# First attention of a two-layer block: projection and heads in one block, with held value weights and later jobs between the first maxima

## The diff under test

The two blocks become one. Only the four jobs of the keys and the first query block, the spread of key head 0 and the spread of the first queries stand before the first maxima; the six other jobs, the values, and the key spreads 1 to 3 are placed after given items of the lead, and spreads 4 to 7 at the second step of every other unit. The copy of the spread keys keeps four heads in place of eight. Jobs use the two score slots and a two-deep copy in place of three banks. VectorE and GpSimd clear the zero-padded key tiles and the value tile during the first load. The values are computed transposed, with their weights held and 512 tokens moving (12 matmuls in place of 48), copied by ScalarE, and turned by eight transposes; ScalarE also takes every spread key copy whole, where VectorE took one half.

```diff
...
-def first_load(nc, chip, x, ident, others):
+def first_load(nc, chip, x, ident, others, att):
...
+        @block.gpsimd
+        def _(pool):
+            att.clear_rest(pool)
         @block.vector
         def _(dve):
+            att.clear_some(dve)
...
+    KREPS = 4
+    def __init__(self, nc, chip, ctx, wq, wk, wv, wo, rep_q, rep_k, lanes):
...
-        self.krep = chip.sb("a_krep", [P, KV_HEADS, T], F32R, ctx)
+        self.krep = chip.sb("a_krep", [P, self.KREPS, T], F32R, ctx)
...
+    def clear_some(self, dve):
+        self.nc.vector.memset(self.kk[0][:].bitcast(mybir.dt.uint32), 0).then_inc(self.zeroed, 1)
+    def clear_rest(self, pool):
+        self.nc.gpsimd.memset(self.vall[:], 0.0).then_inc(self.weights.v_zeroed, 1)
+        self.nc.gpsimd.memset(self.kk[1][:].bitcast(mybir.dt.uint32), 0).then_inc(self.zeroed, 1)
+        pool.wait_ge(self.weights.v_zeroed, 1)
+        self.nc.gpsimd.memset(self.vall[:, :, :, DH:DH + 1], 1.0).then_inc(self.zeroed, 1)
...
-def attention0_project(nc, chip, att):
...
     ps = chip.ps
     UNITS, STEPS = KV_HEADS * NH, NJ
     LEAD = 10
+    KREPS = att.KREPS
+    REP_STEP = 1
     SLOTS, LAG = 4, 2
     SCALE = float(DH) ** -0.5
     BLOCKS = GQ * NJ
...
+        weights = att.weights
+        wd, wvp, rk_r, lane = weights.wd, weights.wv, weights.rk_r, weights.lane
+        hi = chip.sb("ap_hi", [P, 2, HALF], F32R, ctx)
...
+        vT = probs[0:KV_HEADS * DH, SLOTS - 1, 0:2, :]
...
+        JOBS = [(t, half) for t in (4, 0, 1, 2, 3) for half in range(NH)]
+        AT_Q, AT_V, AT_V_TURNED = 0, 2, 6
+        AT_KEYS, AT_JOB = {4: 1, 12: 2, 18: 3}, {8: 4, 10: 5, 14: 6, 16: 7, 20: 8, 22: 9}
         s_place = {}
         s_last = [0, 0]
+        s_job = [0, 0]
         def s_take(key):
             n = len(s_place)
-            s_place[key] = n, n % 2, s_last[n % 2]
+            s_place[key] = n, n % 2, s_last[n % 2], s_job[n % 2]
             s_last[n % 2] = n + 1
+            s_job[n % 2] = key[1] + 1 if key[0] == "job" else 0
+        for k in range(2 * NH):
+            s_take(("job", k))
+        s_take(("rep", 0))
         s_take(("qa", 0))
-        s_take(("qa", 1))
+        for i in range(max(AT_JOB) + 1):
+            if i == AT_Q:
+                s_take(("qa", 1))
+            if i == AT_V:
+                s_take(("v", 0))
+            if i == AT_V_TURNED:
+                s_take(("v turned", 0))
+            if i in AT_KEYS:
+                s_take(("rep", AT_KEYS[i]))
+            if i in AT_JOB:
+                s_take(("job", AT_JOB[i]))
         s_take(("qb", 0))
         for u in range(UNITS):
             for kt in range(STEPS):
+                if kt == REP_STEP and u % NH == 0 and KREPS <= u // NH + 3 < KV_HEADS:
+                    s_take(("rep", u // NH + 3))
...
-                n, slot, before = s_place[key]
+                n, slot, before, job = s_place[key]
                 if before:
                     pe.wait_ge(score_free, before)
+                if job:
+                    pe.wait_ge(job_done, job)
                 return SCORE_BANKS[slot]
...
+            def job(k):
+                t, half = JOBS[k]
+                cols = slice(half * HALF, (half + 1) * HALF)
+                three_parts(ps[:, s_bank(("job", k)), :], nc,
+                            lambda k: wd[0][:, k, t, :, :], lambda k: wd[1][:, k, t, :, :],
+                            lambda k: chip.h_hi[:, k, cols], lambda k: chip.h_lo[:, k, cols],
+                            range(NC)).then_inc(score_full, 1)
+            def values_weights():
+                bank = s_bank(("v", 0))
+                for half in range(NH):
+                    cols = slice(half * HALF, (half + 1) * HALF)
+                    last = three_parts(ps[0:KV_HEADS * DH, bank + half, :], nc,
+                                       lambda k: wvp[0][:, k, :], lambda k: wvp[1][:, k, :],
+                                       lambda k: chip.h_hi[:, k, cols], lambda k: chip.h_lo[:, k, cols], range(NC))
+                last.then_inc(score_full, 1)
+            def values_turned():
+                bank, width = s_bank(("v turned", 0)), KV_HEADS * DH
+                pe.wait_ge(score_free, s_place["v", 0][0] + 1)
+                for j in range(NJ):
+                    last = nc.tensor.transpose(ps[:, bank, j * width:(j + 1) * width],
+                                               vT[:, j // 4, (j % 4) * P:(j % 4 + 1) * P],
+                                               chip.ident[0:width, 0:width])
+                last.then_inc(score_full, 1)
+            def keys(g):
+                bank = s_bank(("rep", g))
+                if g == 0:
+                    pe.wait_ge(weights.r_ready, 1)
+                    pe.wait_ge(job_done, NH)
+                for half in range(NH):
+                    last = nc.tensor.matmul(ps[:, bank + half, :], rk_r[:, g, :],
+                                            qT[:, 4, half * HALF:(half + 1) * HALF], start=True, stop=True)
+                last.then_inc(score_full, 1)
             def spread_q(u):
                 g, qh = group_of(u)
+                pe.wait_ge(job_done, NH + (g // 2) * NH + qh + 1)
...
+            pe.wait_ge(weights.w_split, 1)
+            for k in range(2 * NH):
+                job(k)
+            keys(0)
+            spread_q(0)
+            for i, x in enumerate(lead_blocks):
+                max_blocks(x)
+                if i == AT_Q:
+                    spread_q(1)
+                if i == AT_V:
+                    values_weights()
+                if i == AT_V_TURNED:
+                    values_turned()
+                if i in AT_KEYS:
+                    keys(AT_KEYS[i])
+                if i in AT_JOB:
+                    job(AT_JOB[i])
...
-            spread_q(0)
-            spread_q(1)
-            for x in lead_blocks:
-                max_blocks(x)
...
+                    if kt == REP_STEP and ("rep", u // NH + 3) in s_place and u % NH == 0 and u // NH + 3 >= KREPS:
+                        keys(u // NH + 3)
...
+            def keep_hi(k):
+                n, slot, _, _ = s_place["job", k]
+                act.wait_ge(score_full, n + 1)
+                if k >= 2:
+                    act.wait_ge(job_done, k - 1)
+                nc.scalar.activation(hi[:, k % 2, :], ps[:, SCORE_BANKS[slot], :], ACT.Copy).then_inc(score_free, 1)
+            def keep_keys(g):
+                n, slot, _, _ = s_place["rep", g]
+                act.wait_ge(score_full, n + 1)
+                if g >= KREPS:
+                    act.wait_ge(att.kk_done, (g - KREPS + 1) * GQ)
+                bank = SCORE_BANKS[slot]
+                nc.scalar.activation(krep[:, g % KREPS, :].rearrange("p (h n) -> p h n", h=NH), ps[:, bank:bank + NH, :],
+                                     ACT.Identity, bias=lane[:, 1:2]).then_inc(score_free, 1)
+            def keep_v():
+                n, slot, _, _ = s_place["v", 0]
+                act.wait_ge(score_full, n + 1)
+                bank = SCORE_BANKS[slot]
+                nc.scalar.activation(vT, ps[0:KV_HEADS * DH, bank:bank + NH, :], ACT.Copy).then_inc(score_free, 1)
+            def keep_v_turned():
+                n, slot, _, _ = s_place["v turned", 0]
+                act.wait_ge(score_full, n + 1)
+                nc.scalar.activation(vall[:, :, :, 0:DH].rearrange("p g j d -> p j g d"),
+                                     ps[:, SCORE_BANKS[slot], :].rearrange("p (j g d) -> p j g d", j=NJ, g=KV_HEADS),
+                                     ACT.Copy).then_inc(score_free, 1)
...
+            for k in range(2 * NH):
+                keep_hi(k)
+            keep_keys(0)
             keep_q(qa, "qa", 0)
-            keep_q(qa, "qa", 1)
+            for i in range(max(AT_JOB) + 1):
+                if i == AT_Q:
+                    keep_q(qa, "qa", 1)
+                if i == AT_V:
+                    keep_v()
+                if i == AT_V_TURNED:
+                    keep_v_turned()
+                if i in AT_KEYS:
+                    keep_keys(AT_KEYS[i])
+                if i in AT_JOB:
+                    keep_hi(AT_JOB[i])
...
+                    if kt == REP_STEP and ("rep", u // NH + 3) in s_place and u % NH == 0 and u // NH + 3 >= KREPS:
+                        keep_keys(u // NH + 3)
...
+            def join(k):
+                t, half = JOBS[k]
+                dve.wait_ge(score_free, s_place["job", k][0] + 1)
+                nc.vector.scalar_tensor_tensor(qT[:, t, half * HALF:(half + 1) * HALF],
+                                               hi[:, k % 2, :].bitcast(F32), lane[:, 0:1],
+                                               ps[:, SCORE_BANKS[s_place["job", k][1]], :],
+                                               ALU.mult, ALU.add).then_inc(job_done, 1)
...
-            for x in lead_blocks:
+            for k in range(2 * NH):
+                join(k)
+            for i, x in enumerate(lead_blocks):
                 find_max(x)
+                if i in AT_JOB:
```

(47 more changed lines are left out.)

## The computation

```python
q = (X @ Wq).reshape(B, S, 32, 8).transpose(0, 2, 1, 3)
k = (X @ Wk).reshape(B, S, 8, 8).transpose(0, 2, 1, 3)
v = (X @ Wv).reshape(B, S, 8, 8).transpose(0, 2, 1, 3)
k = jnp.repeat(k, 4, axis=1)
v = jnp.repeat(v, 4, axis=1)
scores = jnp.einsum('bhqd,bhkd->bhqk', q, k) / np.sqrt(8)
weights = jax.nn.softmax(scores, axis=-1)
out = jnp.einsum('bhqk,bhkd->bhqd', weights, v)
return out.transpose(0, 2, 1, 3).reshape(B, S, 256) @ Wo
```

## Baseline

| what | value |
|---|---|
| time, median of 3 | 1237.6 us (1235.33 to 1238.98) |
| profiled execution | 1228.85 us, span 1227.1 us |
| mean granted TensorE clock | 0.971 |
| TensorE busy, share of the span | 1149.1 us, 94% |
| VectorE busy | 825.1 us, 67% |
| ScalarE busy | 616.5 us, 50% |
| GpSimd busy | 218.2 us, 18% |
| 100 to 200 us: TensorE, VectorE, ScalarE, granted clock | 98.27, 77.08, 63.56 us, 1.00 |

### One profiled run, no edit

The page is one execution under the profiler, slowest core; times in us unless marked ns, Lnnn a source line. Parts: engine busy times, 40 slices in busy tenths (PEclk is TensorE's granted clock), DMA queues, the critical chain, the costliest instruction groups (busy, mean ns, idle before and its releaser), DMA issues. The chain is left out here.

```text
span 1227.1 us, 15332 instructions
## 1 busy us (share of the span) xinstructions
PE 1149.1 (94%) x5504; PEld 790.4 (64%) x5504; DVE 825.1 (67%) x1167; ACT 616.5 (50%) x854; POOL 218.2 (18%) x166
## 2 busy tenths in 40 slices
PE   7869999999999999979999989999999878899997
PEld 6635545455455544447788768787878756788885
DVE  5577777777777776156666676464746647677776
ACT  3406666666666666641222255453635325566663
POOL 3400101010110100024354100000000035444440
PEclk8859999999999999988999999999999999999999
DMA  3000000000000000032423010000000011754542
GB/s 131 1 0 1 1 1 1 1 1 1 1 1 1 2 1 1 1 104 80 138 93 136 0 31 18 0 17 1 4 0 0 1 40 33 188 153 140 140 125 69
DMA packets 27624, 50.73 MB, mean 41 GB/s; under 512 B 7184, under 2 KB 14096, under 8 KB 27568
## 3 DMA queue, kind: packets, MB, share of 16 engines
q1 hardware_dynamic: 27568, 49.99, 13.8%
HBM read 48.61 MB, written 1.38 MB: 41 GB/s over the span
## 5 line engine op out<-in xcount | busy, mean ns | idle before, releaser
L720 DVE TENSOR_REDUCE ac_mxp<-ps 128x2 f32<-128x1024 f32 (+1 forms) x337 | 316.5, 965 | 94.2 <-PE ps L610 94.1
L704 ACT ACTIVATE ac_p<-ps 128x1024 f32<-128x1024 f32 x256 | 248.3, 1022 | 116.8 <-PE ps L619 116.5
L610 PE MATMUL ps<-a_kk,ac_qa 128*128 128x512 f32 x512 | 197.3, 447 | 19.3 <-DVE ac_mxp L720 18.7
L610 PEld LDWEIGHTS ps<-a_kk,ac_qa 128*128 128x128 f32 x512 | 93.1, 199 | 123.5 <-DVE ac_mxp L720 97.2
L619 PE MATMUL ps<-ac_qb,a_kk 128*128 128x512 f32 x512 | 160.7, 397 | 0.2 <-ACT ac_qb L679 0.2
L1192 ACT ACTIVATE e_a<-ps 128x512 f32<-128x512 f32 x102 | 61.1, 599 | 155.6 <-PE ps L320 154.8
L633 PE MATMUL ps<-ac_p,a_vall 128*32 128x512 f32 x1024 | 136.0, 604 | 0.0
L1106 DVE TENSOR_TENSOR e_hl<-e_hf,e_hh 128x512 fp32r<-128x512 f32 x96 | 101.0, 1092 | 41.5 <-ACT e_hh L1211 40.9
L619 PEld LDWEIGHTS ps<-ac_qb,a_kk 128*128 128x128 f32 x512 | 95.0, 189 | 27.6 <-ACT ac_p L704 9.0
L320 PE MATMUL ps<-h_hi,e_wh 128*128 128x512 f32 x272 | 108.0, 397 | 0.0
L320 PE MATMUL ps<-h_lo,e_wh 128*128 128x512 f32 x272 | 107.6, 395 | 0.0
(11 more groups left out here) (263 smaller groups left out, 1819.8 us busy)
## 6 DMA issues: line engine op xcount, KB each, us to landing
e_cwb<-e_cwd SPq DMA_DIRECT2D x64, 256.0 KB, 3.8
e_raw<-in_experts SPq DMA_DIRECT2D x34, 256.0 KB, 2.6
e_cwb<-e_cwd SPq DMA_DIRECT2D x16, 512.0 KB
e_raw<-in_experts SPq DMA_DIRECT2D x17, 384.0 KB, 3.2
mo_w<-in_wmod SPq DMA_DIRECT2D x2, 1536.0 KB, 8.5
x_tok<-in_x SPq DMA_DIRECT2D x2, 512.0 KB, 4.6
out_x<-s_o SPq DMA_DIRECT2D x2, 512.0 KB, 3.2
ap_rk<-in_rep_k SPq DMA_DIRECT2D x1, 512.0 KB, 8.5
```

Of the source, the lines that this page charges most:

```text
L610: last = nc.tensor.matmul(ps[:, bank + i, :], qa[:, u % 2, j * P:(j + 1) * P], kk[g % 2][:, h, half * HALF:(half + 1) * HALF], start=True, ...
L704: nc.scalar.activation(probs[:, step % SLOTS, h:h + 2, :], ps[:, bank:bank + 2, :], ACT.Exp, scale=SCALE).then_inc(score_free, 1)
L720: nc.vector.tensor_reduce(flat[:, p:p + size], ps[:, bank:bank + size, :], AX.X, ALU.max)\
```

## Expected

Bound before the lead by a chain (ten jobs, values, key spreads, block change, first spread queries), in it by VectorE alternating with TensorE. Lead's earlier end -9.5 us, late spreads +4.5, sum -5: 1232.5 us, range 1224 to 1241.

## Measured

The edit saved 1.3% of the run time.

The changed kernel takes 1216.63 us (median of 5, 1213.65 to 1224.3) where the kernel before takes 1235.33 (1230.52 to 1238.98): a ratio of 0.987, 95% interval 0.984 to 0.9901. That is faster, and by more than the range given. The profiled execution of the changed kernel took 1224.3 us, the longest of its five, with a span of 1222.5 us and a mean granted clock of 0.976; its stages behind the attention, which the change doesn't touch, took 721.3 us where they took 714.2 in the profile before. So the stretch that the change touches is read by itself.

What follows compares the result with a forecast made beforehand.

Steps and rivals of the forecast that it cites:

- The start of the lead: Ahead of the first maximum: only four jobs, a join, one key spread and copies remain, so it comes some 20 us earlier.
- The lead: Reductions with the moved work: 39 us at full clock, 55 at half, 46 taken, ending at about 82 us, not 92.
- the six later jobs: Jobs moved into the lead: each adds 1.35 us to its pair at full clock, 2.3 at half; together 8 to 14.
- The clock: In the lead: the extra matmuls should win it back in part, so 46 us was taken between 39 and 55.
- the lead before: Kernel before the change: 14 pairs of reductions at clock 0.50, 2.54 us each, 35.6 us in all.
- The late key spreads: Spreads 4 to 7 in TensorE-bound units: two matmuls and a 0.84 us slot wait, about 1.2 us each, +4.5 in all.
- The sum: Whole kernel: -9.5 us from the lead ending earlier and +4.5 from spreads 4 to 7 make -5 us.
- The way to slower, a lead at half clock throughout: Lead of 55 us eats nearly all of the 20 us; late spreads not paid for: 1242 us; slower given 0.16.

## Afterwards

### Why the prediction was wrong on the size and right on the direction

The main cause of the gain: work that TensorE had done ahead of the first maximum now runs inside a stretch that VectorE's reductions pace, where it takes up TensorE's idle time and also holds its clock. From the first job to the first score the kernel went from 65.9 us to 48.6. With all the moved work put back ahead of the lead, and the rest of the change kept, it was 60.9 us, and the kernel took 1230.4 us where the one before took 1231.3. With idle matmuls (nothing reads their product) added to that bare lead, so that its clock went from 0.50 to 1.00, it was 56.0 us. The last 7.4 us to 48.6 are the overlap itself, less what the changed kernel still loses where its clock falls. So of 17.3 us about 4.9 come with the one block and the cheaper start, 4.9 from the clock and 7.4 from the overlap; 4.8 are given back later in the heads, mostly by the late key spreads, which leaves 12.5. These parts are read from one trace of each kernel and can be off by about 1 us.

**The start of the lead: right.** The prediction put the first maximum some 20 us earlier. It went from 29.2 us behind the first job to 9.6, 19.6 less.

**The lead: right in kind, too long by 7 us. This is the step that failed.** The prediction took 46 us, between 39 at full clock and 55 at half; the lead took 39.0. Two terms were mis-sized.

- Each of the six later jobs was to add 1.35 us to its pair of reductions at full clock. Three pairs with two jobs took 7.69 us where three bare ones take 3 x 2.05 = 6.15, so a job adds 0.77 us, and six add 4.6 in place of 8.1. The prediction charged every job alone. The jobs stand in twos: VectorE waited 0.78 us for the first, and the second and ScalarE's copy of it were done while VectorE worked at the first join and two reductions, so that its join had no wait in front of it.
- The clock was to come back "in part". It was 1.00 from 50 to 72 us, the whole stretch with the jobs, and fell only around the value products and in the last pairs. With matmuls added there the value products took 2.9 us in place of 5.0, and the first score came 2.0 us nearer to the first job. That the lead with its half-clock stretches came out at 39 us, the prediction's sum for full clock, is thus a coincidence: the cheaper jobs made up for them.

A smaller part of the miss is the lead before, which the sum counted as 14 pairs of 2.54 us, 35.6 us, and which took 36.7.

**The late key spreads: near in size, wrong in the wait, and so in part luck.** 4.5 us were to be lost in the units that TensorE bounds, for each spread two matmuls and a slot wait of 0.84 us. From the first score to the end of the heads it became 4.8 us longer, and with those four spreads moved to the end of the lead 4.5 us shorter again. But the 0.84 us are idle time of the weight load, in which TensorE's value products run on; with the spread moved away the weight load is idle there for the same time. A step with a late spread took 3.60 us and the same step without it 2.82, so a spread cost 0.78 us and four cost 3.1, not 4.5. The rest lies mostly in the clock: where the heads started at full clock with the spreads still late, their stretch was 1.1 us shorter than in the changed kernel, whose heads start at 0.50.

**The sum: right in sign, under half of what was measured.** -9.5 + 4.5 = -5 was forecast; in the trace it is 9.6 - 29.2 + 39.0 - 36.7 + 4.8 = -12.5 us. The times, 12.3 us less in one comparison and a ratio of 0.987 (0.984 to 0.9901) in the other, agree with that; the rest of the 18.7 us between the medians of the second can't be put down to the attention. Where the forecast had the lead end 9.5 us earlier against the first job, it ended 17.3 us earlier.

**The way to slower, a lead at half clock throughout: did not come.** Its condition is real: with nothing but maxima in it the lead fell to 0.50 after two pairs. What the interleaved lead would take at half clock throughout was not tried.

The Trainium skill says in TensorE: Matmul & The Clock Gate, section "What's actually happening", that the throttled state is the default and that activity releases it. The runs agree: the same reductions ran at 0.50 beside a TensorE with only their products and at 1.00 with three more matmuls a pair, and the kernel before then took 4.8 us less for more work. The Trainium skill also says in Perfetto Trace Analysis, section "Optimization Strategy", that a kernel whose busiest engine changes over time may gain by interleaving those stages; here that was the 7.4 us.

### What to carry to other kernels

Where one engine paces a stretch and TensorE idles in it, later TensorE work put into the gaps can pay twice: a part of its own time disappears (a job of 1.38 us cost 0.77 here), and the stretch can run at the higher clock. Price such an interleaving with two pieces in flight and not one at a time, as a second piece may run while the first is still on its way through the other engines. What doesn't fit into the slack stretch, here four small spreads put into units that TensorE bounds, costs its time there (0.78 us each), and belongs in the slack if there is room for its output. And before a wait is charged, look which engine it belongs to: here the weight load's idle time cost nothing, as the matmuls before it still ran.

### What the runs showed of the hardware that was not expected

In the same part of the program, the clock fell in some runs and stayed up in others. In both traces of the changed kernel it stayed at 1.00 from 54 to 58 us, where TensorE was busy 1.36 and 1.30 us of two successive stretches of 2 us in one of them. With matmuls added earlier in the lead, TensorE was busy 1.37 us from 52 to 54 us, and the clock fell in the next 2 us and was 0.50 from 56 to 58 us. With the last key spreads moved to the end of the lead, which changes no matmul ahead of this place, it was 0.53 from 56 to 58 us. What made the difference isn't shown.

The stages behind the attention, the same in both programs, took 714.2 us in the profile before, and 721.3 and 710.3 us in two profiles of the changed kernel. Between 560 and 580 us the clock was 0.82 in the slowest of them, 0.91 in the fastest and 0.83 in the profile before, so that stretch alone doesn't explain them. A change of 10 us in one stage is thus better read from that stage's trace than from two spans.
